# Two attention blocks on eight cores: the load of the 8 KB of vectors issued by ScalarE between two roundings instead of first

**Trace summary.** How to read it: one execution, slowest core, us unless ns; L and a number is a source line. 1 busy time by engine, 2 the same in 40 slices (tenths; PEclk the granted TensorE clock), 3 DMA queues, 4 the chain that set the end, 5 groups by cost and what they waited for, 6 DMA issues and landing times.

```text
span 78.2 us, 1625 instructions; the slowest of 8 cores (76.7 to 78.2 us)
## 1 busy us (share of the span) xinstructions
PE 64.2 (82%) x650; PEld 54.2 (69%) x650; DVE 46.7 (60%) x124; ACT 31.7 (41%) x59; POOL 22.7 (29%) x36
## 2 busy tenths in 40 slices
PE   0865999999999968999979999999999889961000
PEld 0855887997899936889868898899996546851000
DVE  0055495155963333566569269599898972797920
ACT  3250360040797500455065125089976512004820
POOL 6060450170000790000035020006976340004700
PEclk9999999999999999999999999999999999998555
DMA  0979997000000000000000000000000000000275
GB/s 2 262 87 255 366 329 300 14 0 8 0 0 0 0 8 0 0 0 8 4 0 0 0 0 0 0 4 0 8 0 0 0 0 8 0 0 0 92 253 192
DMA packets 2167, 4.30 MB, mean 55 GB/s; under 512 B 368, under 2 KB 368, under 8 KB 2160
## 3 DMA queue, kind: packets, MB, share of 16 engines
q1 hardware_dynamic: 2016, 4.20, 18.0%
q10 hardware_dynamic: 144, 0.01, 0.1%
HBM read 3.15 MB, written 1.05 MB: 54 GB/s over the span
## 4 chain that ended last, share of the span: by engine, by line
PE 65%; DVE 14%; DMA 5%; ACT 4%; POOL 3%; issue 3%; SPq 0%; DVEq 0%; ACTq 0%; POOLq 0%
PE psum L454 15%; PE psum L234 10%; PE psum L281 8%; PE psum L397 6%; DMA xs<-x 5%; DVE gn_raw L550 5%; PE psum L345 4%; PE psum L352 3%; PE psum L371 3%; PE psum L430 3%; PE psum L443 2%; PE psum L309 2%; PE psum L475 2%; POOL gn_rstd L942 2%; POOL k L979 1%
## 5 line engine op out<-in xcount | busy, mean ns | idle before, releaser
L942 POOL TENSOR_TENSOR gn_rstd<-gn_var,half_neg 128x1 f32<-128x1 f32 x6 | 3.7, 612 | 25.3 <-DVE gn_var L572 25.3
L454 PE MATMUL psum<-w_hi,yn_hi 128*128 128x256 f32 x32 | 9.4, 294 | 0.0
L454 PE MATMUL psum<-w_lo,yn_hi 128*128 128x256 f32 x32 | 9.0, 282 | 0.0
L454 PE MATMUL psum<-w_hi,yn_lo 128*128 128x256 f32 x32 | 9.0, 280 | 0.0
L550 DVE BATCH_NORM_STATS2 gn_raw<-psum 128x6 f32<-128x512 f32 x8 | 5.5, 690 | 2.6 <-PE psum L397 1.8
L454 PEld LDWEIGHTS psum<-w_hi,yn_hi 128*128 128x128 f32 x32 | 6.0, 188 | 0.2
L454 PEld LDWEIGHTS psum<-w_hi,yn_lo 128*128 128x128 f32 x32 | 6.1, 190 | 0.0
L454 PEld LDWEIGHTS psum<-w_lo,yn_hi 128*128 128x128 f32 x32 | 6.0, 188 | 0.0
L965 POOL TENSOR_TENSOR w_lo<-w,w_hi 128x768 fp32r<-128x768 f32 x2 | 3.6, 1818 | 8.5 <-ACT w_hi L838 8.5
L231 PE MATMUL psum<-avg_x 128*128 128x128 f32 x26 | 5.8, 398 | 0.0
L979 POOL TENSOR_TENSOR k<-k_exp,k_rsum 128x256 f32<-128x256 f32 (+1 forms) x6 | 4.9, 817 | 2.6 <-DVE k_rsum L739 2.5
(11 more groups left out here) (132 smaller groups left out, 169.8 us busy)
## 6 DMA issues: line engine op xcount, KB each, us to landing
xs<-x SPq DMA_DIRECT2D x4, 256.0 KB, 5.3
out<-result SPq DMA_DIRECT2D x4, 256.0 KB, 2.6
w<-w_qkv SPq DMA_DIRECT2D x1, 768.0 KB, 9.1
w<-w_kv SPq DMA_DIRECT2D x2, 256.0 KB, 6.8
w0q<-w_q SPq DMA_DIRECT2D x1, 256.0 KB, 7.3
p<-w_proj SPq DMA_DIRECT2D x1, 256.0 KB, 7.7
wo<-w_out SPq DMA_DIRECT2D x1, 256.0 KB, 8.9
vecs<-vectors ACTq DMA_DIRECT2D x1, 8.0 KB, 3.2
```

What stands on the lines that cost most here:

```text
L454: mm = pe.matmul(kv_bank(g, t), lhsT=y_part[:, c, tile(t)], rhs=w_part[:, c, g * KV:(g + 1) * KV], start=c == 0 and t % 2 == 0 and y_part ...
L942: pool.tensor_tensor(gn_rstd[:, s, c:c + 1], gn_var[:, s, c:c + 1], half_neg[:, :], ALU.pow).then_inc(gn_rstd_ready[s][c], 1)
```

**Old kernel.**

| | us |
|---|---|
| time, median of 2 runs | 80.31 (80.02 to 80.61) |
| time of the profiled execution | 80.0 |
| its span on the slowest core (core 3) | 78.2 |
| spans of cores 0 to 3 | 76.7, 76.8, 77.0, 78.2 |
| spans of cores 4 to 7 | 77.9, 77.0, 77.4, 78.0 |
| TensorE busy on core 3 | 64.2 (82%) |
| VectorE busy on core 3 | 46.7 (60%) |
| ScalarE busy on core 3 | 31.7 (41%) |

**Computes.**

```python
def L0(x, gn_w, gn_b, qkv_w, proj_w, proj_b):          # 8 heads, 32 groups
    xn = group_norm(x) * gn_w + gn_b
    q, k, v = split(einsum('oc,bchw->bohw', qkv_w, xn))
    k = softmax(k, axis=-1)
    att = einsum('bhdn,bhen->bhde', k, v)
    out = einsum('bhde,bhdn->bhen', att, q)
    return x + einsum('oc,bchw->bohw', proj_w, out) + proj_b

def L1(x, gn1_w, gn1_b, w_qkv, w_out, b_out, gn2_w, gn2_b):   # 8 heads, 8 groups
    xn = group_norm(x) * gn1_w + gn1_b
    q, k, v = split(einsum('bchw,oc->bohw', xn, w_qkv))
    q = softmax(q, axis=-1); k = softmax(k, axis=-2)
    ctx = einsum('bhdn,bhen->bhde', k, v)
    out = einsum('bhde,bhdn->bhen', ctx, q)
    out = einsum('bchw,oc->bohw', out, w_out) + b_out
    return x + group_norm(out) * gn2_w + gn2_b
```

**Patch.** ScalarE no longer issues the load of the vectors as its first instruction. It rounds the first chunk of x's first half, then issues the load, then rounds the second chunk. Nothing else is altered.

```diff
-            act.dma_start(vecs[:, :, :], vectors).then_inc(vecs_loaded, 16)
             for c in range(CH):
                 if c == 0:
-                    for j in range(NJ):
-                        x_round(0, j)
+                    x_round(0, 0)
+                    act.dma_start(vecs[:, :, :], vectors).then_inc(vecs_loaded, 16)
+                    x_round(0, 1)
                 w0_round(c, k_cols, k_hi_ready)
                 w0_round(c, v_cols, v_hi_ready)
                 if c == 0:
```

**Effect.** Slower: a run takes 7.9% more time than it did.

| | before | after |
|---|---|---|
| time, median | 80.22 us | 85.93 us |
| ratio after / before, 95% interval | | 1.079 (1.073 to 1.085) |
| spans of cores 0 to 3 | 76.7, 76.8, 77.0, 78.2 | 84.0, 81.4, 82.2, 83.2 |
| spans of cores 4 to 7 | 77.9, 77.0, 77.4, 78.0 | 82.4, 82.6, 84.2, 84.3 |

The kernel is 5.7 us slower by the medians, against 0.7 us forecast, and every core is slower.

What follows compares the result with a forecast made beforehand. It took each core to be bound by waiting for its image, then a serial chain from statistics to matmuls. 80.31 us + 0.6 wait on core 3 + 0.1 for cores bunching near the end = 81.0 us, range 80.2 to 82.0.

Steps and rivals of the forecast that it cites:

- 3.4 us of slack on core 3: Ahead of the variance on core 3: vectors land at about 4.0 us, the variance starts at 7.38 us.
- when the vectors land: Load ahead of the variance: issue at 3.9 to 4.5 us, old 3.2 us plus busy engines, landing near 8.0 us.
- The term for the traffic: Added to the vectors' old 3.2 us load time because DMA engines are at 0.98 with weights: 0.2 to 1 us.
- queued weights: Slower case for the vectors' load: landing at 9.0 us behind weights already queued, giving 81.9 us; no separate chance given.
- the wait: VectorE on core 3, ahead of the variance: 8.0 - 7.38 = 0.6 us, absorbed by nothing behind it.
- The issue itself: 0.4 us on ScalarE between the roundings, costing nothing on core 3, where the second rounding waits for data until 5.37.
- the vectors' own packets hold back x's second chunk: Faster case on core 3: the chunk lands a microsecond earlier, vectors at 7.1, giving 80.0 us; no separate chance given.

**Why the prediction was wrong.**

The prediction got the place of the cost right and its size wrong. It said that VectorE waits for the vectors (the 8 KB of norm weights and biases) just ahead of the group's variance, that their load had 3.4 us of slack on core 3, that moving it would eat this slack, and that a later variance moves everything behind it. All of that held: the idle time ahead of the variance grew from 0.76 us, ended by TensorE's average, to 7.09 us on core 7, ended by the vectors' load.

**The step that failed: when the vectors land.** The prediction took the load's old 3.2 us, added 0.2 to 1 us for busy engines, and came to a landing near 8.0 us. They landed at 11.1 to 12.8 us over the cores, 7.5 to 9.1 us after the issue at 3.6 to 3.9 us, and the variance started 3.8 to 5.8 us later than before, core by core. The term for the traffic was therefore 4.3 to 5.9 us, not 0.2 to 1. The old 3.2 us was no property of an 8 KB load: it was the latency of a load with nothing of the other queue ahead of it. The prediction did name queued weights, as a way to a landing at 9.0 us and 81.9 us in all, but it put no bytes to them; what it reasoned from, the share of time that the engines are busy, does not tell how much stands ahead.

The main cause, by measurement: the vectors' packets start only when most of the bytes that SyncE had issued earlier have moved, although ScalarE's queue is another one. When SyncE's later loads were held back, so that 0.79 MB instead of 1.57 to 1.83 MB stood ahead of the same issue, the first packet came at 4.5 to 6.1 instead of 8.0 to 9.0 us, and the kernel took 82.45 instead of 85.93 us. In the changed kernel, core 7, the issue is at 3.75 us. The traffic from 0 to 8.5 us holds no packet of the vectors' queue (queue 10), only 1.48 MB of SyncE's:

```profile
q1 hardware_dynamic: 801, 1.48, 71.9%
```

and from 8.5 to 12.9 us:

```profile
q1 hardware_dynamic: 488, 1.29, 90.0%
q10 hardware_dynamic: 144, 0.01, 2.2%
```

Five kernels compare by what had been issued ahead (ranges are over the eight cores):

| the vectors' load | MB issued ahead | first packet, us | landing, us | issue to landing, us | time, us |
|---|---|---|---|---|---|
| first instruction (before) | 0 | 2.0 to 2.4 | 3.7 to 4.1 | 2.9 to 3.3 | 80.2 |
| at 3.5 to 3.8 us, SyncE held after 0.79 MB | 0.79 | 4.5 to 6.1 | 6.3 to 8.7 | 2.6 to 5.2 | 82.45 |
| at 2.2 us | 0.79 to 1.05 | 4.5 to 6.3 | 7.4 to 10.5 | 5.2 to 8.3 | 83.5 |
| at 3.5 to 3.9 us, nothing issued behind | 1.57 | 7.1 to 8.4 | 9.1 to 10.2 | 5.6 to 6.7 | 83.9 |
| at 3.6 to 3.9 us (after) | 1.57 to 1.83 | 8.0 to 9.0 | 11.1 to 12.8 | 7.5 to 9.1 | 85.9 |

Two terms make up the landing. The first, from the issue to the first packet, goes by the bytes ahead and is the larger one: 4.2 to 5.1 us in the changed kernel, and with nothing issued behind the kernel was still 4.7% slower than before. The second, from the first to the last packet, was 0.8 to 1.8 us with nothing behind, 1.1 to 2.2 us with SyncE held after 0.79 MB, and 2.2 to 3.7 us in the changed kernel. That traffic beside and behind makes it longer is likely, but no run changed that traffic alone.

The order of landing shows the same rule. In the changed kernel the vectors landed 0.2 to 0.7 us after `w0q` (the Q weights), issued at 3.6 us just ahead of them, and before `p` (the projection's weights), issued at 4.05 us just behind them, on seven cores. On the eighth, core 2, x came early, the vectors were issued at 3.58 us, ahead of `w0q` at 3.60, and there they landed before it (11.1 and 11.4 us). It is no strict order: where a load of ScalarE was issued only 0.02 to 0.06 us behind one of SyncE, it sometimes landed first, by 0.2 to 1.0 us, as on two cores of the run with more fillers and on one of the run with a second copy of the load. The number could therefore have been read from the trace of before, where the neighbour at the new place already stood, in the timeline and in the DMA issues of core 3:

```profile
3.59 0.43 SPq L205 DMA_DIRECT2D w0q<-w_q  x1
...
w0q<-w_q SPq DMA_DIRECT2D x1, 256.0 KB, 7.3
```

On core 3 before, `w0q` lands at 3.59 + 7.3 = 10.9 us. A landing of the vectors no earlier than this is a wait of at least 10.9 - 7.38 = 3.5 us on core 3, where the variance started at 7.38 us before, and a time of at least 80.2 + 3.5 = 83.7 us.

The Trainium skill, "DMA: Bandwidth & Descriptors", section "Queues, rings and completion order", says that each DMA engine takes turns between the queues it has work for, packet by packet. By that rule, had the vectors reached the engines soon after their issue, they would have started beside the weights. This case's trace shows no such start: none of the 144 packets moves while 1.48 MB of the other queue do, and for the forecast the measurement decides. The Trainium skill's "Perfetto Trace Analysis", section "Per-instruction lifecycle: what the profiler-reported window actually captures", has the two sequencers that issue such loads share one block that generates the descriptors, the orders that the DMA engines work through; a backlog in such a shared stage would fit, but no run here can show where the packets waited.

**What the prediction left out: the twelve products behind the wait.** It counted only the wait. TensorE idled 4.3 to 6.4 us, and then ran the first twelve 512-column products in 4.35 to 5.49 us, where they took 3.49 to 4.89 us before: 0.6 to 2.0 us more, core by core. At 5.49 us each product is twice as long as in a later stretch of twelve such products in the kernel before, 2.75 us. The granted-clock column reads 1.00, the level of 2.4 GHz, for this stretch of core 0 after and before; the durations, not that column, show the half rate. With fillers (products whose results nobody uses) through the wait, the twelve took 2.74 to 3.03 us and the kernel 84.41 us instead of 85.93. These 1.5 us are not all loss by the change, since the kernel before too spends more on these twelve products than the kernel with fillers; what the change itself added is the 0.6 to 2.0 us. Nor does the length of the idle stretch set the rate: core 3 idled 0.06 us before, and took 4.89 us. The Trainium skill, "TensorE: Matmul & The Clock Gate", section "What's actually happening", has the array at 1.2 GHz after it has idled and at 2.4 GHz when busy; the durations after the long wait and after fillers agree, by 5.49 against 3.03 us on core 3.

**What held.** The issue itself and its 8 KB cost nothing that can be measured: with the vectors loaded first as before and a second copy of the load at the new place, which no computation waited for, the kernel took 80.57 us beside 80.24, ratio 0.998 (0.993 to 1.002). The possibility that the vectors' own packets hold back x's second chunk was not confirmed: with them out of the way that chunk still came late on some cores (its rounding began at 5.66 us on core 3, where it began at 5.37 us before, and at 5.26 us on core 4).

What stays open: in which stage the vectors' descriptors waited, how the stretch from first to last packet divides between sharing and engines that run at different paces, what the pauses in the traffic are, and what more fillers would give the kernel before.

**What to carry to other kernels.**

Give a load that moves to a new place the landing time of its neighbour in the order of issue at that place, across all issuing queues, and not its own old latency: here 8 KB landed within 0.7 us of a neighbour of 256 KB. A small load that something waits for goes ahead of the bulk, and issuing it from a second engine was no way past it here. When a wait grows ahead of TensorE, add what the first products behind it lose in rate.

**What the runs showed of the hardware.**

A load of 8 KB issued from ScalarE moved no packet for 4.2 to 5.1 us, while SyncE's loads moved 1.24 to 1.68 MB in all by then; with 0.79 MB ahead, or 1.05 MB where one more load had been issued 0.05 us earlier, it started after 0.61 to 0.81 MB. In a pause of the traffic, nine packets of one core took 1.5 to 2.2 us each, where most of the large ones take 0.08 us. A DMA issued behind a ScalarE instruction that waits starts together with that instruction, not at its end: 3.75 us for both on core 7, with a rounding of 0.63 us.
